# Expert stage of a gated mixture layer: token numbers after the selection, 16-column spread matrices, and two more places for second-layer weights

## The edit

Only the eight selected candidates of an expert get token numbers, in two halves of four, instead of all candidates ahead of the merge. The values are merged as soon as they have landed. The spread matrix has 16 columns for each expert instead of 32, so a product writes 16 of the 32 rows of its block; eight products with a zero matrix (`spread[:, 1]`, still zero then) first clear the two PSUM tiles. Two groups of second-layer weights get a tile of their own, `w2_x`, and their loads wait for nothing; the other six take places of first-layer groups 0 to 5. Several tiles now share storage.

```diff
 
     EW = 32
     NW = P // EW
+    SW = E // NW
+    AHEAD2 = 2
     NC2 = 2 * NG * K
     with ExitStack() as stack:
         sb, pb, sem = tensors(stack)
         w1_b = sb("w1_b", [P, GR // 2, EG, H])
 
 
-        spread = sb("spread", [P, HC, E * EW])
-        base = sb("base", [P, NG, K])
+        w2_x = sb("w2_x", [P, AHEAD2, EG, H])
+        spread = sb("spread", [P, HC, E * SW])
         mv = sb("mv", [E, 2, NG, K])
         mi = sb("mi", [E, 2, NG, K])
         ms = sb("ms", [E, 2, NG])
 
         place = sb("place", [E, NC2])
-        junk = sb("junk", [E, NC2])
         v8 = sb("v8", [E, K])
         p8 = sb("p8", [E, K], U32)
         p8f = sb("p8f", [E, K])
+        group8 = sb("group8", [E, K], U32)
+        first = sb("first", [E, K])
+        found = sb("found", [E, K])
+        later = sb("later", [E, K])
         idx = sb("idx", [E, K])
         idx_u = sb("idx_u", [E, K], U32)
         negm = sb("negm", [E, 1])
...
         topv = sb("topv", [E, K])
         xg = sb("xg", [E, K, C])
         xgn = sb("xgn", [E, K, C])
+        junk = xgn[:].rearrange("e k c -> e (k c)")[:, 0:NC2]
         st = sb("st4", [E, K, 6])
         mean_var = sb("mean_var", [E, K, 2])
         half = sb("half4", [E, K])
...
         pooled = sb("pooled", [E, C])
         b1 = sb("b1", [P, H])
         b2 = sb("b2", [P, O])
-        h_pre = sb("h_pre", [P, H])
-        out_w = sb("out_w", [P, O])
+        h_pre = b1
+        out_w = b2
         spot = sb("spot", [P, E])
         out_e = sb("out_e", [E, O])
-        diag = sb("diag", [E, K, E])
+        diag = place[:, 0:K * E].rearrange("e (k a) -> e k a", k=K)
         idx_bc = sb("idx_bc", [E, K, E])
         ones = sb("ones4", [E, E])
         lower = sb("lower", [E, E])
-        sel = sb("sel", [E, 2, K, E])
+        sel = [old[:].rearrange("e h g k -> e (h g k)")[:, 0:K * E].rearrange("e (k a) -> e k a", k=K)
+               for old in (mv, mi)]
         sel_t = diag
         dup = sb("dup", [E, K])
         idx_s = sb("idx_s", [E, K])
...
         b_in = sem("b_in")
         v = sem("p4_v")
         pool_s = sem("p4_pool")
-        based = sem("p4_based")
+        values_in = sem("p4_values")
         merged = sem("p4_merged")
+        placed = sem("p4_placed")
         max_s = sem("p4_max")
         exp_s = sem("p4_exp")
         idx_s_done = sem("p4_idx")
...
         scattered = sem("p4_scattered")
         block = stack.enter_context(nc.Block())
 
-        places2 = [w1_a[:, n] for n in range(GR // 2)] + [w1_b[:, n] for n in range(GR // 2)]
+        places1 = [w1_a[:, n] for n in range(GR // 2)] + [w1_b[:, n] for n in range(GR // 2)]
+        places2 = [w2_x[:, n] for n in range(AHEAD2)] + places1[0:GR - AHEAD2]
 
         @block.sync
         def _(sp):
             for h in range(2):
-                sp.dma_start(mv[:, h], cand_v[h * E:(h + 1) * E]).then_inc(merged, 16)
+                sp.dma_start(mv[:, h], cand_v[h * E:(h + 1) * E]).then_inc(values_in, 16)
+            for h in range(2):
+                sp.dma_start(mi[:, h], cand_i[h * E:(h + 1) * E]).then_inc(merged, 16)
             for h in range(2):
                 sp.dma_start(ms[:, h], exp_sum[h * E:(h + 1) * E]).then_inc(merged, 16)
-            sp.wait_ge(based, 1)
-            for h in range(2):
-                sp.dma_start(mi[:, h], cand_i[h * E:(h + 1) * E]).then_inc(merged, 16)
             sp.wait_ge(b_set, 1)
             for w in range(NW):
                 at = slice(w * EW, w * EW + E // NW)
...
             for g in range(GR // 2):
                 sp.dma_start(w1_b[:, g], first_layer(weight1, GR // 2 + g)).then_inc(w1_in[g], 16)
             for g in range(GR):
-                sp.wait_ge(l1_s, g + 1)
+                if g >= AHEAD2:
+                    sp.wait_ge(l1_s, g + 1 - AHEAD2)
                 sp.dma_start(places2[g], weight2[g * EG:(g + 1) * EG, 0:H, :].rearrange("e (p c) o -> p e (c o)", c=HC)
                              ).then_inc(w2_in[g], 16)
 
         @block.gpsimd
         def _(pool):
-
-            for h in range(2):
-                pool.iota(base[h * E:(h + 1) * E], pattern=[[2 * GROUP, NG], [0, K]], base=h,
-                          channel_multiplier=0, allow_small_or_imprecise_dtypes=True)
             pool.iota(place[:], pattern=[[1, NC2]], base=0, channel_multiplier=0,
-                      allow_small_or_imprecise_dtypes=True)
+                      allow_small_or_imprecise_dtypes=True).then_inc(placed, 1)
             pool.memset(half[:], -0.5)
             pool.memset(ones[:], 1.0).then_inc(pool_s, 1)
             pool.wait_ge(pool_s, 1)
...
             pool.memset(b2[:], 0.0).then_inc(b_set, 1)
             pool.memset(spread[:], 0.0).then_inc(zeroed, 1)
             for k in range(K):
-                pool.wait_ge(idx_s_done, k + 1)
+                pool.wait_ge(idx_s_done, k // (K // 2) + 1)
                 pool.indirect_dma_start(out=xg[:, k, :], out_offset=None, in_=out_tokens,
                                         in_offset=bass.IndirectOffsetOnAxis(ap=idx_u[:, k:k + 1], axis=0)
                                         ).then_inc(gathered, 16)
...
                 ins.then_inc(v, 1)
                 dve.wait_ge(v, count[0])
 
-            dve.wait_ge(pool_s, 2)
-            for unit in range(1, GROUP):
-                link(dve.scalar_tensor_tensor(base[:], cand_i[:], float(unit * N), base[:], ALU.is_ge, ALU.add))
-            dve.scalar_tensor_tensor(cand_i[:], base[:], float(N), cand_i[:], ALU.mult, ALU.add).then_inc(based, 1)
-            dve.wait_ge(merged, 16 * 6)
+            dve.wait_ge(values_in, 16 * 2)
             mvf = mv[:].rearrange("e h g k -> e (h g k)")
             mif = mi[:].rearrange("e h g k -> e (h g k)")
             link(dve.max(v8[:], mvf))
             link(dve.max_index(p8[:], v8[:], mvf))
             dve.tensor_scalar(negm[:], v8[:, 0:1], -1.0, None, ALU.mult).then_inc(max_s, 1)
+            dve.tensor_scalar(group8[:], p8[:], 3, None, ALU.logical_shift_right)
             link(dve.tensor_copy(p8f[:], p8[:]))
-            for k in range(K):
-                link(dve.scalar_tensor_tensor(junk[:], place[:], p8f[:, k:k + 1], mif, ALU.is_equal, ALU.mult,
-                                              accum_out=idx[:, k:k + 1]))
-                dve.tensor_copy(idx_u[:, k:k + 1], idx[:, k:k + 1]).then_inc(idx_s_done, 1)
+            link(dve.tensor_copy(first[:], group8[:]))
+            link(dve.tensor_scalar(later[:], first[:], float(NG), float((1 - 2 * GROUP * NG) * N), ALU.is_ge, ALU.mult))
+            link(dve.scalar_tensor_tensor(first[:], first[:], float(2 * GROUP * N), later[:], ALU.mult, ALU.add))
+            dve.wait_ge(placed, 1)
+            dve.wait_ge(merged, 16 * 4)
+            for half_k in range(0, K, K // 2):
+                some = slice(half_k, half_k + K // 2)
+                for k in range(half_k, half_k + K // 2):
+                    last = dve.scalar_tensor_tensor(junk, place[:], p8f[:, k:k + 1], mif, ALU.is_equal, ALU.mult,
+                                                    accum_out=found[:, k:k + 1])
+                    link(last)
+                link(dve.scalar_tensor_tensor(idx[:, some], found[:, some], 1.0, first[:, some], ALU.mult, ALU.add))
+                for unit in range(1, GROUP):
+                    link(dve.tensor_scalar(later[:, some], found[:, some], float(unit * N), float(N), ALU.is_ge, ALU.mult))
+                    link(dve.tensor_tensor(idx[:, some], idx[:, some], later[:, some], ALU.add))
+                dve.tensor_copy(idx_u[:, some], idx[:, some]).then_inc(idx_s_done, 1)
 
             dve.wait_ge(exp_s, 2)
             link(dve.tensor_tensor(eg[:], eg[:], ms[:].rearrange("e h g -> e (h g)"), ALU.mult))
...
             dve.wait_ge(zeroed, 1)
             dve.wait_ge(pT_s, 1)
             for w in range(NW):
-                last = dve.tensor_copy(spread[:, 0, w * EW::NW * EW + 1], ps_p[:, w::NW])
+                last = dve.tensor_copy(spread[:, 0, w * SW::NW * SW + 1], ps_p[:, w::NW])
             last.then_inc(pTc_s, 1)
             dve.wait_ge(ibc_s, 1)
+            dve.wait_ge(pool_s, 2)
             link(dve.tensor_copy(idx_bc[:], ps_i[:].rearrange("e (k a) -> e k a", k=K)))
             for k in range(K):
                 if k == 0:
-                    link(dve.tensor_scalar(sel[:, 0], idx_bc[:], idx[:, k:k + 1], topv[:, k:k + 1],
+                    link(dve.tensor_scalar(sel[0], idx_bc[:], idx[:, k:k + 1], topv[:, k:k + 1],
                                            ALU.is_equal, ALU.mult))
                 else:
-                    link(dve.tensor_scalar(sel_t[:], idx_bc[:], idx[:, k:k + 1], topv[:, k:k + 1],
+                    link(dve.tensor_scalar(sel_t, idx_bc[:], idx[:, k:k + 1], topv[:, k:k + 1],
                                            ALU.is_equal, ALU.mult))
-                    link(dve.tensor_tensor(sel[:, k % 2], sel[:, (k - 1) % 2], sel_t[:], ALU.add))
```

(29 more changed lines are left out.)

## The computation

```python
def _L0_ffn_ref(x, gate_w, gate_b, weight1, weight2):   # x: tokens, normalised
    logits = jnp.einsum('bsd,ed->bse', x, gate_w) + gate_b
    probs = jax.nn.softmax(logits, axis=1)               # over the tokens
    vals, idx = jax.lax.top_k(probs.transpose(0, 2, 1), K)   # K = 8 tokens for each expert
    topv, topi = vals.transpose(0, 2, 1), idx.transpose(0, 2, 1)
    flat_idx = topi.reshape(Bn, K * E)
    gathered = jnp.take_along_axis(x, flat_idx[:, :, None], axis=1).reshape(Bn, K, E, Dn)
    pooled = jnp.einsum('bked,bke->bed', gathered, topv)
    h = jnp.concatenate([pooled.transpose(1, 0, 2), ones], axis=-1)
    h = jax.nn.gelu(jnp.einsum('ebd,edh->ebh', h, weight1), approximate=False)   # 64 x 129 x 512
    h = jnp.concatenate([h, ones], axis=-1)
    out = jnp.einsum('ebh,eho->ebo', h, weight2).transpose(1, 0, 2)              # 64 x 513 x 128
    weighted = jnp.einsum('beo,bke->bkeo', out, topv).reshape(Bn, K * E, O)
    return outputs.at[jnp.arange(Bn)[:, None], flat_idx].add(weighted)
...
t = t + _L0_ffn_ref(_ln_t(t), ...)
```

## Where the time went without the edit

| | us |
|---|---|
| median of three runs | 2973.49 |
| the profiled execution | 2977.3 |
| its span | 2975.6 |
| first instruction of the expert stage on its chain of waits | 2863.77 |
| start of the first-layer products | 2902.72 |
| last second-layer weights landed | 2953.90 |

### Its profile

How to read it: one execution, slowest core, us unless ns; L and a number is a source line. 1 busy time by engine, 2 the same in 40 slices (tenths; PEclk the granted TensorE clock), 3 DMA queues, 4 the chain that set the end, 5 groups by cost and what they waited for, 6 DMA issues and landing times. The chain is left out here.

```text
span 2975.6 us, 75996 instructions
## 1 busy us (share of the span) xinstructions
PE 2748.2 (92%) x17591; PEld 2317.7 (78%) x17591; DVE 2501.6 (84%) x7426; ACT 1956.2 (66%) x4347; POOL 1610.4 (54%) x3825
## 2 busy tenths in 40 slices
PE   6999999999999389999999879999999999999925
PEld 4777777777777289999999878888888888888713
DVE  5999999999999367777777679999999999999942
ACT  4999999999999355555555336666666666666620
POOL 4777777777777100000000157777777777777850
PEclk9999999999999799999999889999999999999967
DMA  4999999999999998999999699989999989998636
GB/s 128 278 317 315 314 318 322 315 315 315 316 316 315 305 341 330 358 358 364 367 363 363 205 350 280 267 270 270 269 270 269 270 270 269 270 272 267 197 125 230
DMA packets 916814, 867.03 MB, mean 291 GB/s; under 512 B 26054, under 2 KB 814028, under 8 KB 904460
## 3 DMA queue, kind: packets, MB, share of 16 engines
q1 hardware_dynamic: 865036, 790.22, 84.0%
q10 hardware_dynamic: 51200, 75.51, 6.8%
q0 software_dynamic: 512, 0.53, 0.1%
HBM read 487.99 MB, written 377.75 MB: 291 GB/s over the span
## 5 line engine op out<-in xcount | busy, mean ns | idle before, releaser
L458 DVE SCALAR_TENSOR_TENSOR stage<-ps_w,mask_T,gates 128x256 f32 (+1 forms) x1152 | 501.5, 479 | 70.3 <-ACT gates L565 55.7
L526 PE MATMUL ps_w<-w_hi,xT_hi 128*128 128x512 f32 x1152 | 506.0, 439 | 0.4 <-DVE xT_lo L445 0.4
L667 DVE TENSOR_TENSOR lo<-raw,hi 128x1152 fp32r<-128x1152 f32 x256 | 336.2, 1355 | 202.1 <-ACT hi L635 144.4
L635 ACT ACTIVATE hi<-raw 128x1152 fp32r (+1 forms) x256 | 304.9, 1242 | 283.2 <-PE ps_p L703 233.8
L844 POOL TENSOR_TENSOR x<-branch,x 128x384 f32<-128x384 f32 x384 | 376.4, 1002 | 147.7 <-DVE branch L1051 127.0
L527 PE MATMUL ps_w<-w_lo,xT_hi 128*128 128x512 f32 x1152 | 455.2, 395 | 0.0
L528 PE MATMUL ps_w<-w_hi,xT_lo 128*128 128x512 f32 x1152 | 454.8, 395 | 0.0
L699 PE MATMUL ps_p<-hi 128*128 128x384 f32 x1152 | 393.0, 341 | 65.6 <-DVE lo L667 62.2
L565 ACT ACTIVATE gates<-ps_w 128x256 f32<-128x256 f32 x1152 | 403.1, 382 | 74.7 <-PE ps_w L528 56.0
L977 ACT ACTIVATE gates<-ps_g 128x384 f32<-128x384 f32 x384 | 188.9, 492 | 368.6 <-PE ps_g L925 367.4
L550 ACT ACTIVATE xn<-xin,small 128x128 f32<-128x128 f32 x960 | 409.0, 490 | 9.7 <-POOL small L493 9.7
(11 more groups left out here) (182 smaller groups left out, 5839.8 us busy)
## 6 DMA issues: line engine op xcount, KB each, us to landing
sides_scratch<-stage SPq DMA_DIRECT2D x144, 1024.0 KB, 7.2
raw<-sides_scratch SPq DMA_DIRECT2D x96, 1536.0 KB, 8.4
xin<-in_x_dram SPq DMA_DIRECT2D x192, 384.0 KB, 4.9
normal_scratch<-xn SPq DMA_DIRECT2D x192, 384.0 KB, 6.8
product_scratch<-prod ACTq DMA_DIRECT2D x128, 576.0 KB, 8.3
prodT<-product_scratch SPq DMA_DIRECT2D x192, 384.0 KB, 3.7
xn<-normal_scratch SPq DMA_DIRECT2D x192, 384.0 KB, 3.5
x<-in_x_dram SPq DMA_DIRECT2D x192, 384.0 KB, 4.5
```

What stands on the lines that cost most here:

```text
L458: dve.scalar_tensor_tensor(stage[:, bass.ds(buf, 1), t, :, :, ii // 2, :, ii % 2].rearrange("p b s g c -> p (b s g) c"), ps_w[tile][:, 0:2 ...
L526: pe.matmul(dst[:], hi[:, at], w_hi[:], start=True, stop=False)
```

## On the chip

About level: a run takes 0.42% less time than it did.

| | before | after |
|---|---|---|
| median, us | 2974.47 (6 runs, 2971.76 to 2979.39) | 2962.91 (6 runs, 2959.41 to 2967.05) |
| ratio, 95% interval | | 0.9958 (0.9946 to 0.997) |
| span of the profiled execution, us | 2975.6 | 2957.7 |

A forecast was written before the change was run, and what follows sets the result against it. Second-layer weight loads were taken to set the end: 10.6 us for two groups, 1 for the stream's start and 0.6 for the selection, about 12 us, from 2973.5 to 2961.5 us, range 2957 to 2966.

The forecast's parts named there:

- Two groups of 5.3 us, 10.6 us in all: Second-layer weight loads: two of eight groups queue directly behind the first-layer loads, six stay behind the products; 10.6 us less.
- 1 us of the stream's start: Start of the second-layer weight stream, about 5 us: most stays exposed, perhaps 1 us goes.
- its own terms: First-layer loads begin at 2874.61, now some 3 us earlier; six groups at 5.3 us each run to about 2905.
- 0.6 us from the selection: Selection ahead of the first-layer products: merge about 5 us earlier, but the end moves little; 0.6 us in the sum.
- The last gather: End of the selection: last gather put at 2885 against 2885.16, at best 1 us earlier, with the products following it.
- Sixteen columns change nothing that counts: First-layer products: sixteen columns change no moving data, 15.78 us stays; clearing products fit in PE's idle time.
- the danger named: First-layer products: without overlap in four row blocks, 15.78 us becomes about 63, kernel about 3010 us; slower given 0.04.
- Nothing changes behind the last load: End of the kernel: all that follows the last second-layer load is unchanged.

## Afterwards

### Why the prediction came out right, and where its steps missed

The forecast was 2961.5 us (2957 to 2966), 12 us less than before; the median is 2962.91 us, 11.6 us less than the 2974.47 us measured with it. The main cause of the gain is that two of the eight groups of second-layer weights no longer wait for first-layer products. From the first waiting load to the products on the last group it took 47.52 us with eight groups and 36.82 us with six: 10.70 us of the 11.94 us by which the expert stage got shorter in the two traces. With those two loads put back behind the products, and all the rest of the change left in, the stretch took 47.65 us again and the kernel 2974.75 us; with one of them put back, 42.19 us and 2968.24 us.

- **Two groups of 5.3 us, 10.6 us in all: held.** It measured 10.70. The price came from the spacing at which issuing was held back by the transfers, and the ladder of eight, seven and six groups confirms it group by group.
- **1 us of the stream's start would go, because the queue nearly runs on: missed in size.** 47.52 less eight times 5.3 leaves 5.1 us of starting, 36.82 less six times 5.3 leaves 5.0; about 0.1 us went. The forecast had the first-layer loads and the two groups ahead, six groups at 5.3 us, run to about 2905 in the time of the trace before, though its own terms (2874.61, less 3, and 31.8) give 2903.4; it left out that this stream has a start as well. From the issuing of the first of them until the rate dropped, to 129 GB/s, the six took about 35.4 us, to about 1 us behind the issuing of the next load. Even so, the saving was almost nothing.
- **0.6 us from the selection: the size was near, the reason was wrong.** The first-layer products start 0.41 us earlier. But with the selection of before put back, the narrow spread matrix kept, they start at the same point (38.46 against 38.44 us into the stage). The selection's earlier merge (5.65 us) is eaten up: the first gather is at 12.52 us in both traces, with the matrix cleared in its way, eight small operations in each half, and the first four places found before any is released. What moved the products by the 0.41 us is likely the shorter clearing: in the kernel before, a cast ahead of the search took 0.47 us and ended with the clearing; with the old selection and the narrow matrix it took 0.15 us. The last gather, too, was misread: the forecast held 2885 against 2885.16 us, which is the seventh of eight; the eighth is issued at 2886.35, 22.48 us into the stage, and at 22.35 us with the change. What the new selection does give was not in the forecast: it lets SyncE issue the first-layer loads 3.1 us earlier, and in the trace the stream ended 1.7 us earlier; the medians, 2963.89 us without it and 2962.91 us with it, are too close to show that.
- **Sixteen columns change nothing that counts: missed.** For the products themselves it holds: the second half of the first layer took 7.04 us with either width (the first half from 8.86 to 10.00 us over the seven kernels, the two widths mixed), so the danger named, that 16-column products would no longer overlap, did not come about. But the matrix has to be cleared, by GpSimd, in 6.93 us before and 3.51 us after, and the new selection's two eight-integer operations of DVE did not end until that was done. With one group loaded ahead, 32 columns delayed the first-layer products by 3.26 us; with the clearing moved behind the gathers they started 4.15 us earlier than that. So the new selection needs the clearing to be short, as the narrow matrix makes it, or out of the way; the changed kernel with its clearing moved was not run. The narrow matrix also gives room: the two groups loaded ahead take 32 KB of each partition, and halving the spread matrix (64 experts x 32 columns x 4 chunks x 4 bytes) frees 16 of them.
- **Nothing changes behind the last load: off by 0.8 us.** The products on the last group took 2.85 us at a mean granted clock of 0.66 instead of 3.64 us at 0.50, the lower of its two levels (1.2 GHz). In the trace after, the clock fell at about 2935.4 us, 0.9 us behind a stop of PE of 2.48 us, and rose at about 2938.8; before, it was low throughout the last two groups, with PE waiting 2.40 and 1.67 us ahead of them. This term differs from kernel to kernel (1.94 us at 1.00, 2.4 GHz, with only one group loaded ahead), with the products the same, and is no merit of the change that a run has shown.

The sum came out because 10.6 of its 12.2 us rested on the spacing of the loads in the trace. The rest is luck: the 1 us that the stream's start did not give was about made up by the 0.8 us of clock that nobody had forecast, and the selection's term came near for a reason other than the one given.

### What to carry to other kernels

Where the end waits for a stream of loads that can only start behind some work, count the pieces that wait: the gain is the spacing of the pieces times the number that can go ahead, as long as the ones ahead are through when the work is. An operation that got faster early in a stage is worth what the next shared event lets through: here the merge came 5.65 us earlier, and the first gather at 12.52 us as before. Look for that event before adding up the parts. And a long clearing on GpSimd should not lie beside small casts or shifts of DVE on the critical path, however short they look.

### What the runs showed of the hardware that was not expected

Two DVE operations of 64x8 elements, 0.15 us long where GpSimd is idle, took 4.3 us beside a clearing of 128x8192 elements on GpSimd and ended 0.03 to 0.04 us behind it; moving the clearing away brought the 0.15 us back. Not every DVE operation is held: beside the clearing of the changed kernel the search for places (FIND_INDEX8) took 0.94 us, as it does with the clearing moved away, and a multiplication of one element per partition 0.15 us.

The Trainium skill, "SBUF — State Buffer", section "Who interferes with whom", states that `copy`, `cast` and `tensor_scalar` can enter modes that hold a pair of ports shared with GpSimd, and that whoever comes first has it for a whole instruction. The trace agrees: the held operations are a `tensor_scalar` and a cast, and they ended with GpSimd's instruction, whether that left them 1 or 4.3 us to wait.

In the second-layer products PE stood still three times with no releaser that the profile shows, before the products that start at 2921.81, 2928.00 and 2934.47 (2.24, 0.92 and 2.48 us; timeline of after):

```profile
2919.17 0.40 PE L1407 MATMUL ps_ow<-w_a,spread 128*16 128x128 f32 x8
2921.81 5.28 PE L1407 MATMUL ps_ow<-w_a,spread 128*16 128x128 f32 x128 [2.24 <-issue]
2928.00 3.47 PE L1407 MATMUL ps_ow<-w_a,spread 128*16 128x128 f32 x120 [0.92 <-issue]
2931.58 0.41 PE L1407 MATMUL ps_ow<-w_b,spread 128*16 128x128 f32 x8
2934.47 5.23 PE L1407 MATMUL ps_ow<-w_b,spread 128*16 128x128 f32 x120 [2.48 <-issue]
```

The stops lie 128 products apart, each 8 products into a weight group whose load had landed. A packet of the instruction queue ran within 0.4 us of the start of the first and the third stop, so fetching of instructions under a full stream of loads is a candidate; no run tested it. The stops did not delay the last group's products, as PE then still waited 0.47 us for their load, but that leaves little: with a third group ahead they could become what the end waits for.
